# A fused embedding-lookup and two-layer feature-crossing tower on 8 cores: near factors and x1 in PSUM, a three-bank ring, and gathers issued two tiles earlier

## The chip, the cores and the metric

The kernel runs as one program on all 8 NeuronCores of one Trainium2 chip; each core does the same work on its own 64 of 512 examples, and nothing is exchanged. The metric is device time of the slowest core in microseconds, the median of several executions.

## The reference, cut to what matters

```python
e = stack([tbl_f[ids[:, f]] for f in range(39)], axis=1)   # 512 x 39 x 16, rows of 39 tables
x1 = relu(einsum('bhd,bmd,shm->bsd', e, e, W1) + b1)        # 128 maps
x2 = relu(einsum('bhd,bmd,shm->bsd', x1, e, W2) + b2)       # 128 maps
h = concatenate([x1.sum(-1), x2.sum(-1), dense_ctx], axis=1)
h = relu(h @ W_top1 + b_top1)
h = relu(h @ W_top2 + b_top2)
y = h @ W_top3
```

## The kernel before, in words

Each core has 64 examples times 16 features, 1024 columns, cut into 8 tiles of 128 columns. The tiles are grouped in five units of 1, 1, 2, 2 and 2 tiles (`UNIT_TILES`, L11), called units 0 to 4 here; "the fifth unit" is unit 4, tiles 6 and 7.

Gathers. GpSimd fetches the table rows by indirect DMA (L327 for the first two units, L334 for the others, five gathers for each unit of two tiles). The first two units are laid out on chip by small matmuls (L390, L399, L404). Of the other three units SyncE stores the gathered rows to a DRAM scratch (L271) and reads them back in two layouts: `near` (L287), the 40 fields repeated three times over 120 partitions, and `far` (L291), the fields shifted, in 7 pieces of 256 columns.

Layer 1 of a unit. VectorE multiplies `near` with each of the 7 pieces of `far` in place (`multiply_pairs`, L682); TensorE sums them with folded weights into the PSUM bank `x1_ps`, one accumulating matmul for each piece (`layer1`, L437). ScalarE then writes relu(x1) twice to SBUF, once rounded (`x1_hi`, L598) and once full (`x1`, L599); VectorE makes the rest `x1_lo` = x1 - x1_hi (`split_lo`, L687) and, later, the sums of x1 over the 16 features (`sum_x1`, L690).

Layer 2 of a tile. 39 fields in ten groups of four. For each group TensorE makes 128 x 512 products in one PSUM bank with three matmuls (hi*hi L472, hi*lo L473, lo*hi L477). Six groups of a tile in most tiles are of kind A: their banks are a ring `ya` of four, ScalarE multiplies each of the four 128-column pieces by its field (L612) into `prod` in SBUF, and GpSimd adds these up (L351). The others are of kind V: ring `yv` of three, VectorE multiplies and accumulates (L706, L709). The sum over all, `sum_x2` (L500, L506), is done by TensorE through an identity into one more bank of ring `ya`, then relu on ScalarE (L620). Since `layer2` of a group writes a bank again, TensorE waits until ScalarE has read what stood in it ring-length entries before (`wait_for_bank`, L451).

The order of the work is written out by hand. Layer 1 of unit u+1 is spread over the groups of unit u: `at` counts groups from the start of the unit (10 for each tile), `T_AT` places the transposes of `near` for the x0 scalars (`transpose_x0`, L429, which wait for the `near` DMA), `PAIRS_AT` the multiplications on VectorE, `L1_AT` the layer-1 matmuls, `RELU_AT` and `LO_AT` what follows. `GATHERS_BEHIND` says behind which addition (tile, number) of GpSimd a gather is issued.

At the start, while data come in, TensorE runs matmuls on a constant (`warm_up`, L384): 10, then after the first three gathers are issued 7, then, once the first layout is made, 1. At the end is a small dense network, called the MLP here (L517 to L537).

Of the kernel before, what the change touches and what calls it, by code (L numbers as in the profile page):

```python
# [6 lines left out]
P = 128  # L7
# [14 lines left out]
def build_tower(nc, dense_t, ids_base, table, routes, spread, w1_both, b_cin, w2_t, w_top1, b_top1,  # L22
# [37 lines left out]
    GM = 4  # L60
# [14 lines left out]
    V_RING, A_RING = 3, 4  # L75
# [28 lines left out]
    assert C1 == A_RING and C2 < V_RING and S == P  # L104
# [19 lines left out]
    with ctx:  # L124
# [37 lines left out]
        x1 = sb("x1", [S, NS])  # L162
# [21 lines left out]
        x1_ps = pb("x1_ps", [P, GM * S])  # L184
        x0_ps = x1_ps[:, 0:UN_MOST // P * FIELDS]
# [3 lines left out]
        far_ps = [[ya[t // FAR_PER_BANK][0:KR, t % FAR_PER_BANK * P:(t % FAR_PER_BANK + 1) * P] for t in range(KT)],  # L189
                  [(yv[V_RING - 1] if t < FAR_HEAD else x1_ps)[0:KR, t % FAR_HEAD * P:(t % FAR_HEAD + 1) * P]  # L190
                   for t in range(KT)]]
        h1_ps = [bank[:, 0:BATCH] for bank in ya]
# [188 lines left out]
        def _(pe):  # L381
# [25 lines left out]
            def lay_out_first():  # L407
                lay_out_near(0)
                warm_up(WARM_UPS[2])
                pe.wait_ge(near_set, 1)  # L410
                spread_far(0, 0, KT, FAR_PER_BANK)
                transpose_first(0)

            def lay_out_second(part):

                if part == 0:
                    pe.wait_ge(near_set, 2)
                    pe.wait_ge(x1_done, 1)
# [124 lines left out]
            warm_up(WARM_UPS[1])  # L543
            pe.wait_ge(routes_in, 16)
# [41 lines left out]
        def _(act):  # L586
# [7 lines left out]
            def relu_x1(u):  # L594
# [4 lines left out]
                nc.scalar.activation(x1[:, unit_cols(u)], out, ACT.Relu, bias=b1c).then_inc(x1_done, 1)  # L599
# [40 lines left out]

            copy_near(0)
# [7 lines left out]
            for tile in range(TILES):  # L649
# [3 lines left out]
                for g, n in groups:  # L653
                    at = (tile - UNIT_START[u]) * NG + g
                    if u + 1 < UNITS and at == X0_AT[u]:
                        copy_x0(u + 1)
                    if u + 1 < UNITS and at == RELU_AT[u]:
# [12 lines left out]
        def _(dve):  # L670
            def multiply_pairs(u, t):
# [5 lines left out]
                elif t == 0:  # L677
                    dve.wait_ge(near_in[u], 16 * KS)
                if u >= ON_CHIP and t in FAR_FIRSTS[u]:
                    dve.wait_ge(far_in[u][FAR_FIRSTS[u].index(t)], 16 * KS)  # L680
                factors = far[u][:, t, :] if u >= ON_CHIP else far_ps[u][t]
                nc.vector.tensor_tensor(far[u][:, t, :], near[u][:], factors, ALU.mult).then_inc(pairs_done, 1)  # L682

            def split_lo(u):
                dve.wait_ge(x1_done, u + 1)
                cols = unit_cols(u)
                nc.vector.tensor_tensor(x1_lo[:, cols], x1[:, cols], x1_hi[:, cols], ALU.subtract).then_inc(lo_done, 1)  # L687
# [187 lines left out]
```

## Time and profile before

| | us |
|---|---|
| median of the runs before | 117.98 |
| lowest, highest of them | 117.47, 119.76 |
| the profiled execution's own time | 117.74 |
| span of its slowest core (core 5) | 115.9 |
| spans of its cores 0 to 7 | 109.3, 113.3, 107.3, 115.4, 110.0, 115.9, 109.4, 109.3 |

The span runs from a core's first instruction to its last; the execution's time is 1.8 us longer than the longest span. Views of the trace give times in microseconds from the start of a core's span. PE is TensorE, PEld its weight load, DVE VectorE, ACT ScalarE, POOL GpSimd, SP SyncE. PEclk is the share of full TensorE clock that was granted: 1.00 is 2.4 GHz, 0.50 is 1.2 GHz.

### The profile page before, as it was taken

How to read it: one execution, taken by the hardware profiler on the slowest of the kernel's cores; microseconds unless marked ns; L12 is line 12 of the kernel's file. 1: busy time of each engine (PE TensorE's matmuls, PEld its weight loads, DVE VectorE, ACT ScalarE, POOL GpSimd, SP SyncE). 2: the span in 40 equal slices, each digit the busy share in tenths (PEclk: the TensorE clock that was granted, in tenths of full speed). 3: DMA queues.
4: the chain of work that ended last, by engine and by line, in shares of the span. 5: the costliest groups of instructions: out<-in, count | busy, mean ns of one | idle time of the engine just before them, and what ended most of it. 6: DMA issues, size and time to landing. Idle time of an engine off the chain costs nothing.

```text
span 115.9 us, 1691 instructions; the slowest of 8 cores (107.3 to 115.9 us)
## 1 busy us (share of the span) xinstructions
PE 106.8 (92%) x493; PEld 86.1 (74%) x493; DVE 69.9 (60%) x195; ACT 66.3 (57%) x222; POOL 70.3 (61%) x65
## 2 busy tenths in 40 slices
PE   5995899999999999689999999199999999999993
PEld 4883698876788787367886687079888878877891
DVE  0005384229954899939899867316692876866310
ACT  4000442467077996059873889444838888788321
POOL 1788041770988898404999999904736669848000
PEclk9999955555599999999999999967999999999999
DMA  3699994132552145000001000479800000000000
GB/s 27 141 201 236 259 287 168 17 22 35 156 157 20 28 128 188 7 6 0 3 3 15 8 6 6 68 211 216 223 3 3 0 3 0 0 0 0 6 0 0
DMA packets 9794, 8.27 MB, mean 71 GB/s; under 512 B 4745, under 2 KB 8713, under 8 KB 9785
## 3 DMA queue, kind: packets, MB, share of 16 engines
q1 hardware_dynamic: 9145, 8.00, 28.4%
q0 software_dynamic: 640, 0.17, 2.1%
q8 instruction: 4, 0.07, 0.2%
q14 instruction: 5, 0.04, 0.1%
HBM read 7.97 MB, written 0.20 MB: 70 GB/s over the span
## 4 chain that ended last, share of the span: by engine, by line
PE 58%; DMA 13%; POOL 11%; DVE 8%; issue 3%; ACT 3%; SPq 1%; POOLq 0%
POOL psum_g L351 8%; PE x_ps L437 8%; DMA routes_sb<-routes 7%; PE ya L472 7%; PE ya L473 6%; PE ya L477 6%; DVE far L682 5%; PE yv L472 5%; PE yv L477 5%; PE yv L473 5%; POOL rows L334 3%; DMA near<-x_scratch 3%; PE yv L390 3%; DMA rows<-table,ids_sb 2%; PE ya L399 2%
## 5 line engine op out<-in xcount | busy, mean ns | idle before, releaser
L612 ACT ACTIVATE prod<-ya,x 128x128 f32<-128x128 f32 x187 | 52.1, 382 | 15.7 <-PE ya L477 13.5
L351 POOL TENSOR_TENSOR psum_g<-psum_g,prod 128x512 f32<-128x512 f32 x29 | 37.6, 1298 | 10.1 <-ACT prod L612 7.8
L709 DVE SCALAR_TENSOR_TENSOR acc<-yv,x,acc 128x128 f32<-128x128 f32 x109 | 31.0, 342 | 9.4 <-PE yv L477 9.4
L472 PE MATMUL ya<-w_hi,x_hi 128*128 128x512 f32 (+1 forms) x47 | 22.3, 474 | 0.6 <-ACT x_hi L598 0.6
L682 DVE TENSOR_TENSOR far<-near,far 120x256 f32<-120x256 f32 x21 | 18.0, 891 | 5.9 <-DMA far<-x_scratch 5.9
L334 POOL DMA_INDIRECT rows<-table,ids_sb x15 | 15.3, 1018 | 6.9 <-PE x_ps L437 4.0
L473 PE MATMUL ya<-w_lo,x_hi 128*128 128x512 f32 (+1 forms) x47 | 19.4, 414 | 0.0
L477 PE MATMUL ya<-w_hi,x_lo 128*128 128x512 f32 (+1 forms) x47 | 19.4, 412 | 0.0
L437 PE MATMUL x_ps<-far,w1s 120*128 120x256 f32 (+1 forms) x70 | 17.9, 376 | 1.0 <-DVE far L682 1.0
L351 POOL TENSOR_TENSOR psum_g<-prod 128x512 f32<-128x512 f32 x8 | 10.7, 1332 | 13.2 <-ACT prod L612 13.1
L437 PEld LDWEIGHTS x_ps<-far,w1s 120*128 120x128 f32 x70 | 12.4, 217 | 4.5 <-DVE far L682 3.1
L472 PE MATMUL yv<-w_hi,x_hi 128*128 128x512 f32 (+1 forms) x33 | 14.9, 451 | 0.0
L473 PE MATMUL yv<-w_lo,x_hi 128*128 128x512 f32 (+1 forms) x33 | 13.3, 404 | 0.0
L477 PE MATMUL yv<-w_hi,x_lo 128*128 128x512 f32 (+1 forms) x33 | 13.3, 404 | 0.0
L472 PEld LDWEIGHTS ya<-w_hi,x_hi 128*128 128x128 f32 x47 | 9.5, 202 | 2.6 <-ACT x_hi L598 1.0
L477 PEld LDWEIGHTS ya<-w_hi,x_lo 128*128 128x128 f32 x47 | 9.4, 200 | 2.2
L384 PE MATMUL x_ps<-warm 128*128 128x256 f32 x36 | 9.9, 436 | 1.2 <-DVE warm L733 1.2
L473 PEld LDWEIGHTS ya<-w_lo,x_hi 128*128 128x128 f32 x47 | 9.3, 198 | 1.3
L384 PEld LDWEIGHTS x_ps<-warm 128*128 128x128 f32 x36 | 7.8, 222 | 2.6 <-DVE warm L733 1.2
L472 PEld LDWEIGHTS yv<-w_hi,x_hi 128*128 128x128 f32 x33 | 6.6, 200 | 1.6 <-issue 0.2
L473 PEld LDWEIGHTS yv<-w_lo,x_hi 128*128 128x128 f32 x33 | 6.7, 202 | 1.4
L477 PEld LDWEIGHTS yv<-w_hi,x_lo 128*128 128x128 f32 x33 | 6.6, 201 | 1.3
(71 smaller groups left out, 95.2 us busy)
## 6 DMA issues: line engine op xcount, KB each, us to landing
w<-w_t SPq DMA_DIRECT2D x4, 512.0 KB, 7.7
far<-x_scratch SPq DMA_DIRECT2D x9, 160.0 KB
far<-x_scratch SPq DMA_DIRECT2D x9, 120.0 KB
wt<-w_top SPq DMA_DIRECT2D x2, 512.0 KB, 6.1
w<-w_both SPq DMA_DIRECT2D x1, 840.0 KB, 8.4
w<-w_t SPq DMA_DIRECT2D x1, 448.0 KB, 9.4
near<-x_scratch SPq DMA_DIRECT2D x9, 40.0 KB
rows<-table,ids_sb POOLq DMA_INDIRECT x15, 2.6
```

The costliest lines, as they stand in the source:

```text
L334: nc.gpsimd.indirect_dma_start(out=rows[u][:, j * D:(j + 1) * D], out_offset=None, in_=table, in_offset=bass.IndirectOffsetOnAxis(ap=ids_s ...
L351: nc.gpsimd.tensor_tensor(out, before, pr[:, j + 1, :], ALU.add).then_inc(added, 1)
L384: nc.tensor.matmul(out, warm[:, 0:P], warm[:, 0:out.shape[1]], start=True, stop=True)
L390: last = nc.tensor.matmul(near_ps[u], picks[lo:hi, j].rearrange("p k m -> p (k m)"), masked[lo:hi, j].rearrange("p b d -> p (b d)"), start ...
L399: last = nc.tensor.matmul(far_ps[u][t], spread_sb[:, t, :], x0m, start=True, stop=True)
L437: last = nc.tensor.matmul(x1_ps[:, 0:UNIT_TILES[u] * P], w1s[:, t, :], far[u][:, t, :], start=(t == 0), stop=(t == KT - 1))
L472: nc.tensor.matmul(out, hi, w2_hi[:, cols], start=True, stop=False)
L473: nc.tensor.matmul(out, hi, w2_lo[:, cols], start=False, stop=False)
L477: nc.tensor.matmul(out, x1_lo[:, tile * P:(tile + 1) * P], w2_hi[:, cols], start=False, stop=True).then_inc(yv_full if KINDS[tile][g] == " ...
L612: last = nc.scalar.activation(prod[:, tile % PROD_BUFS, k, j * S:(j + 1) * S], bank[:, j * S:(j + 1) * S], ACT.Copy, scale=x0_scalar(tile, ...
L682: nc.vector.tensor_tensor(far[u][:, t, :], near[u][:], factors, ALU.mult).then_inc(pairs_done, 1)
L709: nc.vector.scalar_tensor_tensor(out=half, in0=y, scalar=x, in1=half, op0=ALU.mult, op1=ALU.add).then_inc(macs, 1)
```

## The change

Five things are changed together.

1. Near factors. The new PSUM bank `near_bank` takes a copy of `near` of units 2, 3 and 4 that ScalarE makes (`set_near`, at group `NEAR_AT` = 3 of the unit before, behind a wait for the `near` DMA and for the pairs of the unit before). VectorE's multiplication then has one operand in PSUM and one in SBUF, where it had two in SBUF.
2. x1. The full relu(x1) is written in place in `x1_ps` in PSUM and no longer to SBUF. `split_lo` and `sum_x1` read it there, and `sum_x1` is moved to directly behind `split_lo`. Whoever writes `x1_ps` next (`transpose_first(1)`, `transpose_x0`) waits for both.
3. The bank of `near_bank` is taken from ring `ya`, which has three banks instead of four.
4. For unit 2, the transposes, the multiplications and the layer-1 matmuls come one group earlier. Of the gathers of unit 4, two are moved to behind tile 1's additions and the others to tile 2's, where they stood at tiles 2 and 3.
5. Warm-up matmuls: 10, 5, then 2 behind the landing of the first gathered rows, 1 behind that of the second, and 1 after the first layout.

```diff
-    V_RING, A_RING = 3, 4
+    V_RING, A_RING = 3, 3
-    T_AT = [None, 4, 4, 4]
+    T_AT = [None, 3, 4, 4]
-    PAIRS_AT = [[0] * FAR_HEAD + [1] * (KT - FAR_HEAD), [5, 5, 6, 8, 8, 8, 8]] + [[5, 6, 7, 8, 9, 10, 11]] * 2
-    L1_AT = [[6, 6, 6, 6, 7, 7, 7], [7, 7, 8, 9, 9, 9, 9]] + [[9, 10, 11, 12, 13, 14, 15]] * 2
+    PAIRS_AT = [[0] * FAR_HEAD + [1] * (KT - FAR_HEAD), [4, 4, 5, 7, 7, 7, 7]] + [[5, 6, 7, 8, 9, 10, 11]] * 2
+    L1_AT = [[6, 6, 6, 6, 7, 7, 7], [6, 6, 7, 8, 8, 9, 9]] + [[9, 10, 11, 12, 13, 14, 15]] * 2
-    P1_AT = 5
+    NEAR_AT = [None, 3, 3, 3]
-    GATHERS_BEHIND = {(0, 0): 2, (0, 1): 1, (2, 0): 1, (2, 1): 1, (2, 2): 1, (3, 0): 1, (3, 1): 1}
+    GATHERS_BEHIND = {(0, 0): 2, (0, 1): 1, (1, 0): 1, (1, 1): 1, (2, 0): 1, (2, 1): 1, (2, 2): 1}
-    WARM_UPS, WARM_COLS = (10, 7, 1), 256
+    WARM_UPS, WARM_COLS = (10, 5, 2, 1, 1), 256
...
-        x1 = sb("x1", [S, NS])
...
+        near_bank = pb("near_bank", [P, GM * S])
...
             def transpose_x0(u):
                 pe.wait_ge(near_in[u], 16 * KS)
-                pe.wait_ge(x1_done, u)
+                pe.wait_ge(lo_done, u)
+                pe.wait_ge(p1_done, u)
...
             warm_up(WARM_UPS[1])
+            for j in range(2):
+                pe.wait_ge(rows_first_in[j], 16)
+                warm_up(WARM_UPS[2 + j])
...
-                nc.scalar.activation(x1[:, unit_cols(u)], out, ACT.Relu, bias=b1c).then_inc(x1_done, 1)
+                nc.scalar.activation(out, out, ACT.Relu, bias=b1c).then_inc(x1_done, 1)
...
+            def set_near(u):
+
+                act.wait_ge(near_in[u], 16 * KS)
+                act.wait_ge(pairs_done, (u if u > ON_CHIP else 1) * KT)
+                nc.scalar.copy(near_bank[0:KR, 0:UNIT_TILES[u] * P], near[u][:]).then_inc(near_set, 1)
...
-                factors = far[u][:, t, :] if u >= ON_CHIP else far_ps[u][t]
-                nc.vector.tensor_tensor(far[u][:, t, :], near[u][:], factors, ALU.mult).then_inc(pairs_done, 1)
+                if u < ON_CHIP:
+                    near_of, far_of = near[u][:], far_ps[u][t]
+                else:
+                    near_of, far_of = near_bank[0:KR, 0:UNIT_TILES[u] * P], far[u][:, t, :]
+                nc.vector.tensor_tensor(far[u][:, t, :], near_of, far_of, ALU.mult).then_inc(pairs_done, 1)
...
                         if at == LO_AT[u]:
                             split_lo(u + 1)
+                            sum_x1(u + 1)
```

Three places show what the engines' programs now hold. First VectorE in tile 1, before: the accumulations of tile 1's first two V groups (L709; two L706 stand ahead of them), the sum of x1 of unit 1 (p_t at L690), and the seven multiplications for unit 2 (far) with the accumulations of the other two V groups among them.

```order
L709 SCALAR_TENSOR_TENSOR acc<-yv,x,acc 128x128 x6
L690 TENSOR_REDUCE p_t<-x 128x8
L682 TENSOR_TENSOR far<-near,far 120x256 x2
L709 SCALAR_TENSOR_TENSOR acc<-yv,x,acc 128x128 x4
L682 TENSOR_TENSOR far<-near,far 120x256 x5
L709 SCALAR_TENSOR_TENSOR acc<-yv,x,acc 128x128 x3
```

The same place in the changed kernel, shown on into the work at tile 2's start; L698 is the multiplication, L731 the sum of tile 0's x2, L703 the rest x1_lo of unit 2, L707 the sum of its x1.

```order
L726 SCALAR_TENSOR_TENSOR acc<-yv,x,acc 128x128 x6
L698 TENSOR_TENSOR far<-near_bank,far 120x256 x3
L726 SCALAR_TENSOR_TENSOR acc<-yv,x,acc 128x128 x4
L698 TENSOR_TENSOR far<-near_bank,far 120x256 x4
L726 SCALAR_TENSOR_TENSOR acc<-yv,x,acc 128x128 x3
L731 TENSOR_REDUCE p_t<-x 128x8
L703 TENSOR_TENSOR x_lo<-x_ps,x_hi 128x256
L707 TENSOR_REDUCE p_t<-x_ps 128x16
```

Three of the seven multiplications now stand ahead of the next group's accumulations and four behind it, and the sum of x1 has left this place and follows L703.

Second, GpSimd from tile 1's first addition on, before. A row without psum_g as an input is the first addition of a tile; L334 is a gather.

```order
L351 TENSOR_TENSOR psum_g<-prod 128x512
L351 TENSOR_TENSOR psum_g<-psum_g,prod 128x512 x4
L351 TENSOR_TENSOR psum_g<-prod 128x512
L334 DMA rows<-table,ids_sb 128x16
L351 TENSOR_TENSOR psum_g<-psum_g,prod 128x512
L334 DMA rows<-table,ids_sb 128x16
L351 TENSOR_TENSOR psum_g<-psum_g,prod 128x512
L334 DMA rows<-table,ids_sb 128x16
L351 TENSOR_TENSOR psum_g<-psum_g,prod 128x512 x2
L351 TENSOR_TENSOR psum_g<-prod 128x512
L334 DMA rows<-table,ids_sb 128x16
```

And in the changed kernel.

```order
L351 TENSOR_TENSOR psum_g<-prod 128x512
L334 DMA rows<-table,ids_sb 128x16
L351 TENSOR_TENSOR psum_g<-psum_g,prod 128x512
L334 DMA rows<-table,ids_sb 128x16
L351 TENSOR_TENSOR psum_g<-psum_g,prod 128x512 x3
L351 TENSOR_TENSOR psum_g<-prod 128x512
L334 DMA rows<-table,ids_sb 128x16
L351 TENSOR_TENSOR psum_g<-psum_g,prod 128x512
L334 DMA rows<-table,ids_sb 128x16
L351 TENSOR_TENSOR psum_g<-psum_g,prod 128x512
L334 DMA rows<-table,ids_sb 128x16
```

Unit 4's five gathers begin behind tile 1's first addition and the last of them stands behind tile 2's third; it stood behind tile 3's second.

Third, ScalarE in unit 2 before: the x1 activations of unit 2, tile 1's relu, and the products up to the copy of the x0 scalars (L590).

```order
L598 ACTIVATE x_hi<-x_ps,b_sb 128x256
L599 ACTIVATE x<-x_ps,b_sb 128x256
L612 ACTIVATE prod<-ya,x 128x128 x12
L590 COPY x<-x_ps 128x80
L612 ACTIVATE prod<-ya,x 128x128 x4
```

And in the changed kernel, where L650 is the copy into the bank.

```order
L603 ACTIVATE x_hi<-x_ps,b_sb 128x256
L604 ACTIVATE x_ps<-x_ps,b_sb 128x256
L617 ACTIVATE prod<-ya,x 128x128 x8
L650 COPY near_bank<-near 120x256
L617 ACTIVATE prod<-ya,x 128x128 x4
L595 COPY x<-x_ps 128x80
L617 ACTIVATE prod<-ya,x 128x128 x4
```

One copy of 256 columns is new, between the products of the second and the third A group.

## Rows read from the trace of the kernel before

**Rows 1.** Windows, TensorE, core 5: stretch, its length and busy time, PEclk, DMA share, GB/s.

```profile
20.95:36.61 15.66, 15.66 (x62) 0.66 0.36 73
36.61:49.77 13.16, 11.64 (x53) 1.00 0.30 81
49.77:58.05 8.28, 8.28 (x41) 1.00 0.02 3
58.05:69.14 11.09, 11.01 (x50) 1.00 0.09 7
69.14:81.69 12.55, 9.85 (x41) 0.86 0.58 128
81.69:91.90 10.21, 10.21 (x50) 1.00 0.19 50
...
108.69:115.90 7.21, 5.29 (x45) 1.00 0.01 2
```

**Rows 2.** The same view of core 0.

```profile
17.01:27.82 10.81, 10.81 (x63) 1.00 0.44 93
27.82:43.41 15.59, 12.19 (x54) 0.98 0.43 107
43.41:54.48 11.07, 11.07 (x41) 0.72 0.02 3
```

**Rows 3.** The same view of core 1, its start and its end.

```profile
0.00:18.17 18.17, 15.93 (x77) 1.00 0.83 205
104.85:113.30 8.45, 6.63 (x45) 0.71 0.01 2
```

**Rows 4.** The same view of core 5, around its first layout.

```profile
7.00:10.21 3.21, 3.21 (x16) 1.00 0.99 189
...
14.60:20.95 6.35, 6.35 (x30) 0.50 0.64 203
```

**Rows 5.** Timeline, core 5, TensorE: start, length, what, [idle before, what ended it].

```profile
12.03 1.07 PE L390 MATMUL yv<-masked,picks 128*120 128x128 f32 x6 [1.66 <-DVE masked L743]
```

**Rows 6.** Timeline, core 1, the same instructions.

```profile
12.17 1.07 PE L390 MATMUL yv<-masked,picks 128*120 128x128 f32 x6 [1.03 <-issue]
```

**Rows 7.** Instructions of line L682, core 5: min/median/max ns.

```profile
L682 DVE TENSOR_TENSOR far<-near,far x21: 408/730/1987, 40.9 to 85.9; 120x256 f32<-120x256 f32 x21
L682 DVE TENSOR_TENSOR far<-near,ya x7: 280/281/289, 14.5 to 16.1; 120x128 f32<-120x128 f32 x7
```

**Rows 8.** Timeline, core 0, end of tile 1, one engine after the other.

```profile
35.97 6.12 DVE L682 TENSOR_TENSOR far<-near,far 120x256 f32<-120x256 f32 x5
...
36.30 5.51 POOL L351 TENSOR_TENSOR psum_g<-psum_g,prod 128x512 f32<-128x512 f32 x4
...
38.04 0.60 PE L437 MATMUL x_ps<-far,w1s 120*128 120x256 f32 x2
...
42.14 0.70 PE L437 MATMUL x_ps<-far,w1s 120*128 120x256 f32 x2 [0.71 <-DVE far L682]
```

**Rows 9.** Who waited for whom, core 0, TensorE: total us, times, longest.

```profile
PE ya L477 <- DVE x_lo L687: 0.7, 1, 0.7
```

**Rows 10.** Timeline, core 5: two gathers, the later the last of unit 4, and its first use.

```profile
59.89 0.96 POOL L334 DMA_INDIRECT rows<-table,ids_sb  x1 [0.16 <-POOL psum_g L351]
...
67.59 0.96 POOL L334 DMA_INDIRECT rows<-table,ids_sb  x1 [0.16 <-POOL psum_g L351]
...
75.51 0.31 PE L429 MATMUL x_ps<-routes_sb,near 40*128 40x40 f32 x2 [2.70 <-DMA near<-x_scratch]
```

**Rows 11.** Timeline, core 5, tile 2: ScalarE's products of group 5 and relu, and TensorE's group 8.

```profile
49.62 0.47 ACT L599 ACTIVATE x<-x_ps,b_sb 128x256 f32<-128x256 f32 x1
...
54.73 1.17 ACT L612 ACTIVATE prod<-ya,x 128x128 f32<-128x128 f32 x4
...
56.58 0.40 PE L472 MATMUL ya<-w_hi,x_hi 128*128 128x512 f32 x1
```

**Rows 12.** Landings of the first gathered rows (tile rows_first), core 5; the first two are issued at 3.11 and 4.47.

```profile
DMA to landing us min/median/max: 5.9/6.9/8.0
```

More of the change, by code:

```diff
@@ L103, in build_tower @@
     DENSE = dense_t.shape[0]
-    assert C1 == A_RING and C2 < V_RING and S == P
+    assert C1 == A_RING + 1 and C2 < V_RING and S == P
     ring_a = []
@@ L188, in build_tower @@
         FAR_PER_BANK = 2
-        far_ps = [[ya[t // FAR_PER_BANK][0:KR, t % FAR_PER_BANK * P:(t % FAR_PER_BANK + 1) * P] for t in range(KT)],
+        far_ps = [[(ya + [near_bank])[t // FAR_PER_BANK][0:KR, t % FAR_PER_BANK * P:(t % FAR_PER_BANK + 1) * P] for t in range(KT)],
                   [(yv[V_RING - 1] if t < FAR_HEAD else x1_ps)[0:KR, t % FAR_HEAD * P:(t % FAR_HEAD + 1) * P]
                    for t in range(KT)]]
-        h1_ps = [bank[:, 0:BATCH] for bank in ya]
+        h1_ps = [bank[:, 0:BATCH] for bank in ya + [near_bank]]
         h2_ps = [bank[:, 0:BATCH] for bank in yv[0:C2]]
@@ L408, in lay_out_first @@
                 lay_out_near(0)
-                warm_up(WARM_UPS[2])
+                warm_up(WARM_UPS[4])
                 pe.wait_ge(near_set, 1)
@@ L417, in lay_out_second @@
                     pe.wait_ge(near_set, 2)
-                    pe.wait_ge(x1_done, 1)
+                    pe.wait_ge(lo_done, 1)
+                    pe.wait_ge(p1_done, 1)
                     transpose_first(1)
@@ L656, in _ @@
                         copy_x0(u + 1)
+                    if u + 1 < UNITS and at == NEAR_AT[u]:
+                        set_near(u + 1)
                     if u + 1 < UNITS and at == RELU_AT[u]:
@@ L677, in multiply_pairs @@
                 elif t == 0:
-                    dve.wait_ge(near_in[u], 16 * KS)
+                    dve.wait_ge(near_set, u + 1)
                 if u >= ON_CHIP and t in FAR_FIRSTS[u]:
                     dve.wait_ge(far_in[u][FAR_FIRSTS[u].index(t)], 16 * KS)
-                factors = far[u][:, t, :] if u >= ON_CHIP else far_ps[u][t]
-                nc.vector.tensor_tensor(far[u][:, t, :], near[u][:], factors, ALU.mult).then_inc(pairs_done, 1)
+                if u < ON_CHIP:
[3 more added lines that the diff above has]
+                nc.vector.tensor_tensor(far[u][:, t, :], near_of, far_of, ALU.mult).then_inc(pairs_done, 1)
             def split_lo(u):
@@ L686, in split_lo @@
                 cols = unit_cols(u)
-                nc.vector.tensor_tensor(x1_lo[:, cols], x1[:, cols], x1_hi[:, cols], ALU.subtract).then_inc(lo_done, 1)
+                nc.vector.tensor_tensor(x1_lo[:, cols], x1_ps[:, 0:UNIT_TILES[u] * P], x1_hi[:, cols],
+                                        ALU.subtract).then_inc(lo_done, 1)
             def sum_x1(u):
                 nc.vector.tensor_reduce(p1_t[:, UNIT_START[u] * TB:(UNIT_START[u] + UNIT_TILES[u]) * TB],
-                                        x1[:, unit_cols(u)].rearrange("s (b d) -> s b d", d=D), AX,
+                                        x1_ps[:, 0:UNIT_TILES[u] * P].rearrange("s (b d) -> s b d", d=D), AX,
                                         ALU.add).then_inc(p1_done, 1)
@@ L759, in _ @@
             split_lo(0)
+            sum_x1(0)
             split_w2_lo(2)
```

2 lines of the change are left out of this document (removed).

## The prediction

> **What bounds the kernel now.** I read the spans of the eight cores first, as the metric is the slowest: six lie between 107.3 and 113.3 us and two at 115.4 and 115.9. So there are two questions, what a typical core spends and what the slowest spends on top. Then I cut core 5 (slowest) and core 0 (typical) into tiles, each stretch from the first layer-2 matmul of a tile to that of the next [rows 1, 2]. The reader is to see that TensorE is busy through nearly all of it: a tile without layer-1 work takes 8.28 us, one with it 10.21, at full clock. What is longer is loss, and there are four kinds.
>
> First, core 5's clock. From 14.60 to 20.95 the granted clock is 0.50, the 1.2 GHz level, and tile 0 runs at 0.66 and takes 15.66 us where core 0 takes 10.81 at 1.00 [rows 1, 2, 4]. What TensorE did before: it sat idle 1.66 us until 12.03, since the rows and routes came late [rows 5]. Core 1 got its data as late (12.17), was idle 1.03 us, and its clock stayed at 1.00 to tile 0's start at 18.17 [rows 3, 6].
>
> Second, the end of tile 1. On core 0 tile 1 takes 15.59 us with 12.19 busy [rows 2]. The timeline shows VectorE in its five multiplications for unit 2 for 6.12 us, while GpSimd adds for 5.51 us in the same stretch; TensorE's layer-1 matmuls follow at that pace (idle 0.71 ahead of the last, two more like it between) [rows 8]. The instruction view says the multiplication takes 408 ns at best, 730 in the median, 1987 at worst [rows 7]: they are the same 120x256 elements, and it is the long ones that lie beside GpSimd's additions. Those with one operand in PSUM, 120x128, are 280 to 289 ns all seven, though GpSimd works in part of that stretch too [rows 7]. After this starved stretch core 0's clock is 0.72 in tile 2, which takes 11.07 us where core 5 at 1.00 takes 8.28 [rows 1, 2].
>
> The Trainium skill (page "SBUF — State Buffer", section "Who interferes with whom") has it that a VectorE instruction with two SBUF inputs contends with a GpSimd instruction that reads SBUF, and one with at most one SBUF input does not. By that rule both groups of [rows 7] come out as they do, so the trace agrees.
>
> Third, the gathers of unit 4. The last is issued at 67.59 on core 5, its `near` is used at 75.51 after 2.70 us of idle TensorE [rows 10], and tile 4 takes 12.55 us at a clock of 0.86 [rows 1].
>
> Fourth, smaller: at tile 1's start TensorE waits 0.7 us for x1_lo on core 0 [rows 9].
>
> **The change part by part.** The sum is made on core 5's span of 115.9 us in the profiled execution.
>
> Warm-ups. Fifteen are done about one pair earlier than the seventeen, then TensorE waits for the first rows. One costs 0.40 us at full clock (8 in 3.21, two records each [rows 4]). The first gather is issued at 3.11 and lands up to 8.0 us later, at 11.1; the second, from 4.47 with the median 6.9, at 11.4 [rows 12]. Two more until 11.9 and the last until about 12.3 to 12.4, where the layout began at 12.03: +0.4 us. Bounds: 0, where the layout's own inputs are later, and +1.2, three warm-ups behind a late landing. What they give: the idle just ahead of the layout, 1.66 us, shrinks to nothing, with another before the landings in its place, and one more warm-up is run. I take it that core 5 then behaves as core 1 did, full clock to tile 0's start at 18.17 and through tile 0. That is 20.95 - 18.17 = 2.8, and 15.66 - 10.81 = 4.85: -7.6 us.
>
> Tile 1. The multiplications: seven at about 0.41 us instead of five in 6.12 and two before them. Three stand one group earlier and four behind the next accumulations, 1.6 us of work, so VectorE is ahead of TensorE and the end is TensorE's. A layer-1 matmul of TensorE's own pace costs 0.32 us: tile 5 has six more of them than tile 2 and takes 10.21 against 8.28 [rows 1]. So the last four take 1.3 us from 38.04 on, with the drain of the last done at about 39.7 instead of 42.84 [rows 8]: -3.1 on core 0. x1_lo without contention is done before TensorE asks: -0.7 [rows 9], and about 0.2 more since the sum of x1 no longer stands ahead of it. So 15.59 becomes 11.7. Core 5, already at 13.16, gets to the same: -1.5. Cost of one multiplication from PSUM: between 408 (uncontended) and 730 (the median of all 21; nothing relieved) [rows 7]; I take 408, the nearest row being the 128-column ones, which cost with PSUM what others cost from SBUF.
>
> Tile 2. Core 0's 11.07 becomes 8.28; core 5's is 8.28 already: 0 for core 5, -2.8 on a core like 0.
>
> Tile 3. Core 5's 11.09 is 0.9 over tile 5's 10.21 [rows 1]; three of its layer-1 matmuls wait for contended multiplications: -0.9.
>
> Tile 4. The fifth gather goes out behind tile 2's third addition. In the order it moves up past four additions; the gather that stands at its new place in the trace is issued at 59.89, 7.7 us earlier. Against the 2.70 us wait that is enough, also for ScalarE, whose new copy waits for the same DMA two groups earlier, some 1.2 us: -(12.55 - 8.28) = -4.3, of which 2.7 is the wait and 1.6 the half clock behind it. What is queued behind that copy on ScalarE are products; 7.7 - 2.7 - 1.2 leaves 3.8 us of room. What is late next: nothing of unit 4, but GpSimd carries two more gathers of 0.96 us and their gaps, 2.3 us, in tile 1. On core 0 its additions there end at 41.8; they would end near 43.4, less what contention gave back, and TensorE asks for that sum two thirds into tile 2, 5.5 us after a start near 39.5, at 45.0: hidden by 1.6 us.
>
> The three-bank ring. TensorE needs the bank of three A entries before. In tile 2 of core 5 group 8's matmuls start at 56.58 and would need group 5's products, which end at 54.73 + 1.17 = 55.9; the new copy ahead of them, which I price like an activation of 256 columns, 0.47, moves this to 56.4 [rows 11]. 0.2 is left, and a hand-over takes about that. This is the tightest place of a tile and comes in the first tile of three units: 0.1 each, taken as +0.3 us; bounds 0 and 0.47 for each of the six tiles 0 to 5, 2.8.
>
> At no cost: relu in place (0.47 us as now, ScalarE idle around it), the wait of the transposes for two more signals (the two instructions end more than two groups ahead of them), and the sum of x1, moved into VectorE's idle time.
>
> Sum: 115.9 + 0.4 - 7.6 - 1.5 - 0.9 - 4.3 + 0.3 = 102.3 us. A core like 0, span 109.3, gets 109.3 + 0.3 - 3.9 - 2.8 and about 2 from tiles 4 and 5, some 101. The cores then lie close together, and the slowest is likely to be one that has something left. Core 1 ran the MLP at a clock of 0.71 in 8.45 us against core 5's 7.21 [rows 1, 3]: +1.2. That makes 103.5. The execution's time is 1.8 above the span, 105.3, on the scale of 117.74; the median of the runs shown is 0.24 above that, which I leave out.
>
> **The rivals.**
>
> (A) The early fall stays on some core. For it: the idle is moved, not removed; the gap after fifteen warm-ups is as long as that of before, just earlier, and what is added is one warm-up. Against: the layout is no longer the first thing after idleness. Price: up to 7.6 us as on core 5, half of it where it ends sooner. 102.3 + 1.8 + 3.8 to 7.6 = 107.9 to 111.7, middle 109.8.
>
> (B) The multiplication is not relieved, so the change doesn't do what it says. Against it are [rows 7], but there the PSUM operand was the other factor. Tiles 1 and 3 and the clock in tile 2 stay; only the start and tile 4 gain. A core like 1, 113.3, loses about 3.4 with the gathers: 109.9, time 111.7.
>
> (C) GpSimd becomes late: with 2.3 us more in tile 1 and 3 gathers in tile 2 the additions reach `sum_x2` after TensorE. The 1.6 us cover is then gone, and 1 to 2 us are lost at one or two places: 107.
>
> (D) Slower than before. The mechanism is the ring: with three banks TensorE stops for ScalarE at each double A group, and these stops keep the clock at the lower level. It decides once stops are long enough for that: core 5's tile 0 shows the price, 15.66 against 10.81, 1.45 times [rows 1, 2]. Over tiles 2 to 5, 37 us by the above, that is +16.6: 105.3 + 16.6 = 121.9. For it: the 0.2 us margin. Against: in the trace ScalarE is ahead at every other group by 0.7 us or more, and TensorE at the lower clock would be slow enough to never stop.
>
> **How the numbers follow.** The forecast 105.3 has 0.62 (its own range 102.8 to 107.2), (A) 0.20, (B) 0.05, (C) 0.10, (D) 0.03. The low end is a core like 0 as the slowest, 101 + 1.8, less 0.3 for the ring: 102.5. The high end 110.0 takes in (C) and the middle of (A); outside lie the rest of (A), (B), (D), and a little below. A measurement of this kernel tells about 2% from no change: under 115.6 is faster. (A), (B) and (C) are all under it, so faster 0.95; same 0.02 for a mild form of (D), slower 0.03.
>
> **What would show it.** Right: the multiplications of unit 2 to 4 at 400 to 450 ns all, also beside additions; tile 1 near 11.7 us on every core; tile 2 at 8.3 with a clock of 1.00; no wait for `near` of unit 4 on TensorE; tile 4 at 8.3; layer-2 matmuls waiting for products at most 0.1 us at a place; warm-up records between 11 and 12.4 us on the cores with late rows and no stretch at 0.50 before tile 1. Wrong: long multiplications, a wait of `sum_x2` for GpSimd, many short waits for products, or a start at 20 us or later with a clock of 0.50.

## The result, and the profile after

The changed kernel takes 106.59 us (median; 104.93 to 108.68), the kernel before beside it 117.72 (117.24 to 119.76). The ratio is 0.8855, 95% interval 0.8593 to 0.9117: faster by over 2%. Ratios here are of each kernel's fast executions alone (for the changed kernel 104.93 and one of 103.56 that is not in its median), so they differ from the quotient of the medians and leave out most executions with a long stretch at a low clock. The profiled execution took 104.93 us, with a slowest span of 103.1 (the forecast: 105.3 and 103.5).

First the spans of all cores, changed kernel, with the mean granted clock:

```profile
core 0: 101.2 us, clock 0.996
core 1: 103.1 us, clock 0.978
...
core 4: 100.9 us, clock 1.000
core 5: 102.8 us, clock 0.976
...
core 7: 100.5 us, clock 1.000
```

Six cores lie within 1.1 us, and the two longer ones, cores 1 and 5, each have a stretch at a lower clock. The windows of core 5, TensorE, one for each tile (stretch, length, busy time, PEclk, DMA share, GB/s), answer to [rows 1]:

```profile
0.00:18.32 18.32, 16.31 (x79) 1.00 0.85 203
18.32:29.14 10.82, 10.82 (x62) 1.00 0.30 45
29.14:40.80 11.66, 11.10 (x54) 1.00 0.43 86
40.80:49.06 8.26, 8.26 (x41) 1.00 0.39 104
49.06:59.27 10.21, 10.21 (x50) 1.00 0.18 30
59.27:67.42 8.15, 8.15 (x41) 1.00 0.80 214
67.42:77.64 10.22, 10.22 (x50) 1.00 0.06 14
...
94.41:102.83 8.42, 6.61 (x45) 0.71 0.01 2
```

Length and busy time are equal in every tile but tile 1, where 0.56 us is left. Against [rows 1] core 5 gains 2.63 at the start, 4.84 in tile 0, 1.50 in tile 1, 0.02 in tile 2, 0.88 in tile 3 and 4.40 in tile 4, and loses 1.21 in the MLP: 13.1 in all, its span goes from 115.9 to 102.8. Tiles 1 to 7 take the same time within 0.02 us on all eight cores, where in the kernel before tile 1 took 13.16 on core 5 and 15.59 on core 0 [rows 1, 2].

The multiplications on core 5 (min/median/max ns, first and last start) answer to [rows 7]:

```profile
L698 DVE TENSOR_TENSOR far<-near_bank,far x21: 411/415/424, 33.2 to 70.7; 120x256 f32<-120x256 f32 x21
L698 DVE TENSOR_TENSOR far<-near,ya x6: 279/280/286, 14.8 to 15.8; 120x128 f32<-120x128 f32 x6
```

The long ones are gone: 424 ns at most where it was 1987, and the median has become what the minimum was. The timeline of core 5 in tile 1, VectorE, then GpSimd, then TensorE (start, length, what; in brackets idle time before and what ended it), answers to [rows 8]:

```profile
35.71 1.41 DVE L698 TENSOR_TENSOR far<-near_bank,far 120x256 f32<-120x256 f32 x4
39.41 0.87 DVE L726 SCALAR_TENSOR_TENSOR acc<-yv,x,acc 128x128 f32<-128x128 f32 x3 [2.28 <-PE yv L479]
...
35.99 1.29 POOL L351 TENSOR_TENSOR psum_g<-prod 128x512 f32<-128x512 f32 x1
...
40.81 4.17 POOL L351 TENSOR_TENSOR psum_g<-psum_g,prod 128x512 f32<-128x512 f32 x3
...
37.82 1.03 PE L439 MATMUL x_ps<-far,w1s 120*128 120x256 f32 x4
...
46.25 0.60 PE L502 MATMUL ya<-eye_sb,psum_g 128*128 128x128 f32 x4
```

The last four multiplications end at 37.12, beside a GpSimd addition, and the last layer-1 matmuls start at 37.82 with no wait: VectorE is now ahead of TensorE. GpSimd, with two more gathers, is done with tile 1's additions at 44.98, and TensorE asks for them at 46.25: 1.3 us of cover.

What TensorE waited for on core 5, whole span (total us, times, longest), against the waits for `masked`, `far` and `near` of before:

```profile
PE x_ps L384 <- DVE warm L750: 1.2, 1, 1.2
PE x_ps L384 <- DMA rows_first<-table,ids_sb: 0.8, 1, 0.8
PE ya L474 <- ACT x_hi L603: 0.6, 1, 0.6
```

Core 1, the slowest, fell to the 1.2 GHz level early. TensorE's and ScalarE's timelines around the first layout, and the clock of the stretch that follows (windows):

```profile
11.63 1.01 PE L390 MATMUL yv<-masked,picks 128*120 128x128 f32 x6
12.56 0.70 PE L384 MATMUL x_ps<-warm 128*128 128x256 f32 x2
13.87 1.57 PE L399 MATMUL ya<-near,spread_sb 40*120 40x128 f32 x12 [0.60 <-ACT near L644]
...
13.55 0.27 ACT L644 COPY near<-yv 120x128 f32<-120x128 f32 x1 [11.52 <-PE yv L390]
...
16.60:20.10 3.50, 3.50 (x15) 0.51 0.44 135
```

ScalarE's copy of the first `near` factors starts 1.92 us after the layout's first matmul; on six of the eight cores it starts after 1.04 to 1.30. TensorE stands 0.60 us for it, and the clock falls from 16.6 to 20.1. There is no wait ahead of the layout here, the thing the new warm-ups were to remove.

### The profile page after: what moved, and what is told of

The parts are those of the page before. It is cut to its first block, busy times and chain, and to the rows that moved or that the text cites. A ratio compares the mean times of both kernels' runs of the same rounds, so it can differ in the third digit from the quotient of the medians.

```text
span 103.1 us, 1702 instructions; the slowest of 8 cores (100.5 to 103.1 us)
## 1 busy us (share of the span) xinstructions
PE 98.8 (96%) x495; PEld 81.6 (79%) x495; DVE 58.7 (57%) x195; ACT 66.3 (64%) x225; POOL 69.9 (68%) x65
## 4 chain that ended last, share of the span: by engine, by line
PE 92%; ACT 4%; issue 2%; DVE 0%
PE ya L474 11%; PE x_ps L439 11%; PE ya L479 10%; PE ya L475 10%; PE x_ps L384 10%; PE yv L474 7%; PE yv L475 7%; PE yv L479 7%; PE yv L390 3%; PE ya L502 3%; ACT prod L617 2%; PE yv L532 2%; PE ya L399 2%; PE ya L508 1%; PE x_ps L495 1%
## 5 line engine op out<-in xcount | busy, mean ns | idle before, releaser
L617 ACT ACTIVATE prod<-ya,x 128x128 f32<-128x128 f32 x187 | 51.9, 389 | 11.7 <-PE ya L479 8.3
L334 POOL DMA_INDIRECT rows<-table,ids_sb x15 | 15.1, 1006 | 5.1 <-PE x_ps L439 2.2
L475 PE MATMUL ya<-w_lo,x_hi 128*128 128x512 f32 (+1 forms) x47 | 18.5, 394 | 0.0
L479 PE MATMUL ya<-w_hi,x_lo 128*128 128x512 f32 (+1 forms) x47 | 18.5, 394 | 0.0
L439 PE MATMUL x_ps<-far,w1s 120*128 120x256 f32 (+1 forms) x70 | 16.4, 350 | 0.0
L474 PE MATMUL yv<-w_hi,x_hi 128*128 128x512 f32 (+1 forms) x33 | 14.1, 428 | 0.0
L475 PE MATMUL yv<-w_lo,x_hi 128*128 128x512 f32 (+1 forms) x33 | 12.6, 382 | 0.0
L479 PE MATMUL yv<-w_hi,x_lo 128*128 128x512 f32 (+1 forms) x33 | 12.6, 382 | 0.0
L384 PE MATMUL x_ps<-warm 128*128 128x256 f32 x38 | 11.3, 465 | 1.2 <-DVE warm L750 1.2
L384 PEld LDWEIGHTS x_ps<-warm 128*128 128x128 f32 x38 | 8.9, 239 | 2.9 <-DVE warm L750 1.2
L698 DVE TENSOR_TENSOR far<-near_bank,far 120x256 f32<-120x256 f32 x21 | 8.0, 416 | 0.0
L723 DVE TENSOR_SCALAR acc<-yv,x 128x128 f32<-128x128 f32 x16 | 4.9, 347 | 4.4 <-PE yv L479 2.6
```

The source lines that it names most:

```text
L334: nc.gpsimd.indirect_dma_start(out=rows[u][:, j * D:(j + 1) * D], out_offset=None, in_=table, in_offset=bass.IndirectOffsetOnAxis(ap=ids_s ...
L384: nc.tensor.matmul(out, warm[:, 0:P], warm[:, 0:out.shape[1]], start=True, stop=True)
L439: last = nc.tensor.matmul(x1_ps[:, 0:UNIT_TILES[u] * P], w1s[:, t, :], far[u][:, t, :], start=(t == 0), stop=(t == KT - 1))
L474: nc.tensor.matmul(out, hi, w2_hi[:, cols], start=True, stop=False)
L475: nc.tensor.matmul(out, hi, w2_lo[:, cols], start=False, stop=False)
L479: nc.tensor.matmul(out, x1_lo[:, tile * P:(tile + 1) * P], w2_hi[:, cols], start=False, stop=True).then_inc(yv_full if KINDS[tile][g] == " ...
```

## The experiments

Two questions: which part gives what, and what decides the early fall. They ran on four chips. "Before beside it" is the kernel before on the same chip. Medians of different chips aren't a fair comparison, so tile times and ratios carry the argument. A tile's time is that of the cores without a fall of the clock in it.

**Which part of tile 1.** Three parts are undone, one at a time.

Near factors from SBUF again:

```diff
-                    near_of, far_of = near_bank[0:KR, 0:UNIT_TILES[u] * P], far[u][:, t, :]
+                    near_of, far_of = near[u][:], far[u][:, t, :]
```

> The changed kernel with one thing undone: the multiplications of units 2 to 4 take near from SBUF again, so both operands are in SBUF; ScalarE's copy into near_bank, its wait and the three-bank ring stay. If it is the contention with GpSimd that made them long: 120x256 multiplications go from a median of 417 ns back to 700 or more with a worst of 1300 or more, tile 1 from 11.67 us to about 14 to 15, tile 3 from 10.21 to about 10.8, and on several cores the clock falls to 0.50 in tile 2 (from 8.26 to 9.7 to 11 us): slowest core about 106 to 108, time 108 to 111. If it was the order of the groups (one group earlier) that brought the gain of tile 1: the multiplications may be long, but tile 1 stays under 12.3 us and the time within 2 us of the changed kernel.

Measured: 108.62 us (107.12 to 112.61; before beside it 115.55). Tile 1 takes 12.92, tile 3 11.1, tile 2 8.26 at a clock of 1.00. Core 2:

```profile
L698 DVE TENSOR_TENSOR far<-near,far x21: 406/1090/2172, 32.4 to 73.2; 120x256 f32<-120x256 f32 x21
```

So, undone alone, the operand's place is worth 1.25 us in tile 1 and 0.88 in tile 3, and its absence alone doesn't bring back the fall in tile 2.

The same, with GpSimd's additions replaced by small memsets (the sums of the kind A products are left out):

```diff
-                nc.gpsimd.tensor_tensor(out, before, pr[:, j + 1, :], ALU.add).then_inc(added, 1)
+                nc.gpsimd.memset(asked[:, at:at + 1], 0.0).then_inc(added, 1)
...
```

> Leaves out GpSimd's additions of the products (each is a memset of one element that only signals), and reads near from SBUF as the run before; psum_g is zero. If the partner in the contention is GpSimd's addition: all 21 multiplications of 120x256 with both operands in SBUF take 405 to 430 ns, as with an operand in PSUM, and tile 1 is 11.7 us. If two operands in SBUF are long by themselves, or other traffic (DMA, ScalarE's writes) lengthens them: median over 500 ns still.

Measured: 106.34, a single execution. Core 2:

```profile
L702 DVE TENSOR_TENSOR far<-near,far x21: 410/417/445, 33.2 to 70.8; 120x256 f32<-120x256 f32 x21
```

The multiplications read both operands from SBUF and still take 417 ns in the median and 445 at most, and tile 1 takes 11.67. The long ones need both, two SBUF operands and GpSimd's additions beside them. The Trainium skill (page "SBUF — State Buffer", section "Who interferes with whom") has it that a VectorE instruction with two SBUF inputs contends with a GpSimd instruction that reads SBUF, and not with one that only writes it, as a memset does. By that rule, the trace agrees.

x1 written to SBUF and read there, as before:

```diff
-                nc.scalar.activation(out, out, ACT.Relu, bias=b1c).then_inc(x1_done, 1)
+                nc.scalar.activation(x1[:, unit_cols(u)], out, ACT.Relu, bias=b1c).then_inc(x1_done, 1)
...
```

> The changed kernel with the full x1 in SBUF again (split_lo has two SBUF operands, sum_x1 reads SBUF, right behind it as now). By my sum: TensorE waits for x1_lo at tile 1's start for up to 0.7 us and tile 1 takes 12.2 to 12.5 instead of 11.67; elsewhere x1_lo is early; time +0.5 to +1. If moving sum_x1 away was all of it: tile 1 within 0.2 us of 11.67 and the time the same.

Measured: 106.26 (105.61 to 107.72; before beside it 115.55); tile 1 takes 12.62 to 12.67, 1.0 more. Core 2, VectorE's timeline and TensorE's wait:

```profile
28.65 1.55 DVE L704 TENSOR_TENSOR x_lo<-x,x_hi 128x128 fp32r<-128x128 f32 x1
...
PE ya L480 <- DVE x_lo L704: 0.7, 1, 0.7
```

The subtraction takes 1.55 us, where in the changed kernel it takes 0.27, and the 0.7 us wait of [rows 9] is back.

1.25 and 1.0 leave 1.65 of the 3.9 us. Is that the order, which has unit 2's work one group earlier?

```diff
-    T_AT = [None, 3, 4, 4]
+    T_AT = [None, 4, 4, 4]
-    PAIRS_AT = [[0] * FAR_HEAD + [1] * (KT - FAR_HEAD), [4, 4, 5, 7, 7, 7, 7]] + [[5, 6, 7, 8, 9, 10, 11]] * 2
+    PAIRS_AT = [[0] * FAR_HEAD + [1] * (KT - FAR_HEAD), [5, 5, 6, 8, 8, 8, 8]] + [[5, 6, 7, 8, 9, 10, 11]] * 2
-    L1_AT = [[6, 6, 6, 6, 7, 7, 7], [6, 6, 7, 8, 8, 9, 9]] + [[9, 10, 11, 12, 13, 14, 15]] * 2
+    L1_AT = [[6, 6, 6, 6, 7, 7, 7], [7, 7, 8, 9, 9, 9, 9]] + [[9, 10, 11, 12, 13, 14, 15]] * 2
```

> The changed kernel with the second block's transposition, multiplications and layer-1 matmuls put back where the kernel before has them in tile 1 (one group later); both operands stay in PSUM. The change took 3.9 us from tile 1; operand in PSUM is worth 1.25 of it and x1 in PSUM 1.0 (each undone alone). Theory 1, that the remaining 1.65 is the earlier order's own: tile 1 takes 13.0 to 13.6 here, and the median is 107.9 to 108.5 us. Theory 2, that the order is worth little by itself and the three act together (x1_lo comes in time only if all are there, so that each one undone alone shows less than its share): tile 1 takes 11.7 to 12.3, the median is 106.5 to 107.3.

Measured: 104.90 (104.61 to 105.39; before beside it 114.82), ratio 0.9254, interval 0.9155 to 0.9352. Tile 1 takes 11.68, so the order is worth 0.02 us. Theory 1 is refuted; theory 2 had the tile, and the median lies under both. Then both operands in SBUF, in the new order (the edits of the first and the third together):

> The changed kernel with both operands read from SBUF by VectorE again (near factors of the later units, and x1), in the new order, with the new places of the gathers, three ring banks and new warm-ups. Theory 1, that tile 1's two operand parts add up: tile 1 takes 13.8 to 14.2, tile 3 11.1 to 11.4, tile 2 8.3 with no fall of the clock, and the median is 109 to 110.5 us; then the order's own part is 15.6 - 14.0 = 1.6. Theory 2, that a tile 1 this long stops TensorE long enough for the clock to fall in tile 2 as in the kernel before: granted clock 0.50 in tile 2 on three or more cores, tile 2 at 10 to 12, the median at 111 to 113.5.

Measured: 111.20 (110.07 to 112.11; before beside it 114.82), ratio 0.9798, interval 0.9634 to 0.9962. Tile 1 takes 16.2, not 14.0: the two parts undone together cost 4.5 us, alone 1.25 and 1.0. The sum of theory 1 is refuted, and with the old order the kernel before has only 15.59 [rows 2]. Theory 2 is right on the clock: in the profile four of the eight cores fall in tile 2. Core 6 and core 2 (windows, tiles 1 and 2):

```profile
28.38:44.54 16.16, 12.68 (x54) 0.98 0.47 114
44.54:55.62 11.08, 11.08 (x41) 0.72 0.07 7
...
27.56:43.77 16.21, 12.71 (x53) 1.00 0.43 106
43.77:52.04 8.27, 8.27 (x41) 1.00 0.03 3
```

Why together they cost double is in the timelines of core 2, first with `near` alone in SBUF, then with both there:

```profile
36.64 3.22 DVE L698 TENSOR_TENSOR far<-near,far 120x256 f32<-120x256 f32 x4
...
36.97 0.96 POOL L334 DMA_INDIRECT rows<-table,ids_sb  x1 [0.15 <-POOL psum_g L351]
37.95 1.29 POOL L351 TENSOR_TENSOR psum_g<-psum_g,prod 128x512 f32<-128x512 f32 x1
39.39 0.97 POOL L334 DMA_INDIRECT rows<-table,ids_sb  x1 [0.16 <-POOL psum_g L351]
```

```profile
37.14 5.31 DVE L699 TENSOR_TENSOR far<-near,far 120x256 f32<-120x256 f32 x4
...
37.04 1.28 POOL L352 TENSOR_TENSOR psum_g<-psum_g,prod 128x512 f32<-128x512 f32 x1
38.48 0.97 POOL L335 DMA_INDIRECT rows<-table,ids_sb  x1 [0.16 <-POOL psum_g L352]
39.47 4.12 POOL L352 TENSOR_TENSOR psum_g<-psum_g,prod 128x512 f32<-128x512 f32 x3
```

In the first the four multiplications run from 36.64 to 39.86 beside one whole addition and two gathers, in 3.22 us. In the second they run from 37.14 to 42.45 with additions from 37.04 to 38.32 and from 39.47 on, in 5.31 us. With x1_lo late as well, VectorE comes to the four multiplications 9.6 us after tile 1's start instead of 8.3, and GpSimd's work beside them is another; that this shift is the whole reason isn't shown. What a contended operation costs depends on what stands beside it, so these parts have no price of their own. The two gathers in this place are those that the change itself moved to tile 1; on GpSimd they stand where the kernel before has additions.

**The gathers.** Unit 4's gathers back at their old additions:

```diff
-    GATHERS_BEHIND = {(0, 0): 2, (0, 1): 1, (1, 0): 1, (1, 1): 1, (2, 0): 1, (2, 1): 1, (2, 2): 1}
+    GATHERS_BEHIND = {(0, 0): 2, (0, 1): 1, (2, 0): 1, (2, 1): 1, (2, 2): 1, (3, 0): 1, (3, 1): 1}
```

> The changed kernel with unit 4's gathers where they were (behind additions of tiles 2 and 3). By my sum: the last gather is issued some 8 us later, TensorE and ScalarE wait for near of unit 4 in tile 4 for 2 to 5 us on every core (the tiles ahead are now faster, GpSimd as slow as before), tile 4 takes 11 to 13 us instead of 8.15, and its end at half clock on some; time 109 to 112. If the gathers were hidden anyway once GpSimd is free of contention: tile 4 stays at 8.2 to 9 us and the time within 1 us of the changed kernel.

Measured: 110.61 (107.77 to 113.62; before beside it 115.55). Core 7, the wait, and tile 4:

```profile
PE x_ps L431 <- DMA near<-x_scratch: 2.8, 1, 2.8
...
59.08:71.73 12.65, 9.82 (x41) 0.87 0.48 104
```

Tile 4 takes 10.1 to 13.3 us, on six of the eight cores with the clock at 0.50 for 3.4 us within it. The place of the gathers is worth 2.0 to 5.1 us on a core, in one step with the clock.

**The ring.** The kernel before with a ring of three banks:

```diff
-    V_RING, A_RING = 3, 4
+    V_RING, A_RING = 3, 3
...
```

> The kernel before with three banks in ring A and the fourth spare. If three banks cost something: TensorE waits for products, 0.1 to 0.5 us at several places a tile, +0.6 to +3 us. If they cost nothing, as I took it but for 0.3 us: tile times on a core at full clock are within 0.1 us of before, and the time is the same.

Measured: 115.81 (114.85 to 118.26), ratio 1.0034, interval 0.9833 to 1.0235; tiles 0, 1 and 3 take 10.82, 15.57 and 11.09 on core 0, as before. The fourth bank did nothing for the kernel before. With the new copy on ScalarE beside three banks, the changed kernel's TensorE has no wait for products on any core either.

**The warm-ups.** The changed kernel with 10, 7 and 1 as before, and the kernel before with 10, 5, 2, 1 and 1:

```diff
-    WARM_UPS, WARM_COLS = (10, 5, 2, 1, 1), 256
+    WARM_UPS, WARM_COLS = (10, 7, 1), 256
...
```

> The changed kernel with the warm-up matmuls of before (10, 7, 1, none behind the rows). If the new ones keep the clock: of the profiled cores one to three show 0.50 before tile 1 with tile 0's start past 20 us, and the slowest core is at 104 to 110, time 106 to 112, clearly above the changed kernel. If the early fall is a matter of when data come and the new warm-ups do nothing: the same share of cores falls as in the changed kernel and the times agree within 1.5 us; cores without a fall start tile 0 about 0.3 us earlier than with the new ones.

> The kernel before with the new warm-ups alone. If they are worth the 7.6 us of my sum on the slowest core: no core starts tile 0 past 19 us, the slowest core is one with the fall in tile 2 and late gathers, 110 to 113.5, time 112 to 115, 2 to 5% faster than before. If they do nothing: 117 to 118.5, some core at 115 or more with a clock of 0.50 before tile 1.

Measured: the first 106.16 (104.30 to 107.90; before beside it 117.55), ratio 0.9119, interval 0.8921 to 0.9317; no core of the profile falls early. The second 114.61 (113.67 to 116.81), ratio 0.9966, interval 0.9801 to 1.0131; core 6, whose layout was the earliest (10.53), falls from 14.4 to 21.2. So there is no clear effect of the warm-ups' new places. The second's median is 2.9 us under that beside it (117.55), from four executions against eleven, with a ratio near 1, so a gain of some size is neither shown nor excluded. What is refuted is that they keep every core from an early fall.

Counting the early falls in the profiles of the eleven kernels that have one idle matmul behind the layout (the kernels before and after among them, the three that follow not): old warm-ups 3 of 24 cores, new ones 8 of 64. What the fallen cores have in common is another thing. The copy of `near` starts over 1.2 us after the layout's first matmul on 27 of the 88 cores, and 10 of the 11 falls are among these; among the 61 others there is one, core 5 of the kernel before, with its 1.66 us of idle time [rows 5].

So what lets the clock fall, TensorE's standing or something that also makes the copy late? Three runs. First a small idle matmul of 64 columns behind each of the first six layer-1 matmuls of unit 0:

```diff
                 layer1(0, t)
+                if t < KT - 1:
+                    warm_up(1, yv[1][:, 0:64])
```

> The changed kernel with a 64-column idle matmul into a free bank behind each but the last of the first unit's seven layer-1 matmuls, where TensorE waits for VectorE. If early falls of the clock come of too little work of TensorE there: no core shows 0.50 before tile 1, the start of tile 0 moves by 0 to +0.5 us, and the median goes from about 106.5 to 104.5, with the highest under 106. If the early fall is not touched by it: one core of eight still falls in some runs and the time is 0 to 0.6 us longer.

Measured: 110.44 (105.78 to 112.25; before beside it 117.55), ratio 0.9237, interval 0.9059 to 0.9415. From the first layer-1 matmul to the next layout it now takes 3.09 us (core 0) where it took 1.76 (changed kernel, core 4), and two cores of the profile are at 0.50 for 10.3 us, longer than in any other profile but that of core 5 of the kernel before. Idle work there doesn't help.

Then the copy on VectorE, just ahead of its multiplications:

```diff
-            copy_near(0)
             for c in range(W2_HEAD):
...
+                    if t == 0 and u == 0:
+                        dve.wait_ge(near_full, 1)
+                        nc.vector.tensor_copy(near[0][:], near_ps[0]).then_inc(near_set, 1)
```

> The changed kernel, but the first unit's near factors are copied out of PSUM by VectorE just ahead of its multiplications, instead of by ScalarE. Theory 1, that the clock falls early because ScalarE's first copy starts late and TensorE stands between layout and spreading: the copy starts at most 1.3 us after the first layout matmul on every core, no core has granted clock 0.50 before tile 1 (1 in 8 of cores had it before), and the median of the runs is 105 to 106.5 us, 0 to 1.5 below the changed kernel's 106.6. Theory 2, that the late copy has nothing to do with ScalarE (the matmuls' end reaches any engine late, or the fall comes from something else): one or two cores still fall in the profile, with starts of tile 0 at 19.4 or later, and the median stays at 106 to 107. The copy itself on VectorE should cost within 0.1 us of what it costs on ScalarE.

Measured: 106.25 (103.43 to 106.68; before beside it 114.82). The profiled execution has no early fall and took 103.43. But on three cores VectorE's copy is late too: it starts 1.47 to 1.77 us after the layout's first matmul, where the other five start it after 1.04. Core 3:

```profile
11.81 1.01 PE L390 MATMUL yv<-masked,picks 128*120 128x128 f32 x6
12.74 0.70 PE L384 MATMUL x_ps<-warm 128*128 128x256 f32 x2
13.15 1.04 ACT L630 CAST w_hi<-w 128x1024 fp32r<-128x1024 f32 x1 [1.55 <-issue]
13.58 0.29 DVE L687 COPY near<-yv 120x128 f32<-120x128 f32 x1 [2.55 <-PE yv L390]
```

ScalarE, with no part in the copy now, also stands for 1.55 us at that time, with no releaser in the trace. The six runs show the rest by the mean clock of each core. 3.4 us at 0.50 in a span of some 103 make it 0.983, 6.9 us make it 0.967, and a fall in the MLP 0.972 to 0.979. Counting those below 0.972 or from 0.980 to 0.990 as early falls, there are 6 of 48 here, once more one in eight (and 4 of 40 with the changed kernel, 4 of 32 with the old order, 7 of 32 with x1 in SBUF; a short fall with a drop just ahead of the span's end, as core 1's 0.978 above, escapes this count). So theory 1 has fallen: the copy is late on another engine too, and the falls go on.

Last, the idle matmuls where TensorE stands, four instead of one between layout and spreading:

```diff
-    WARM_UPS, WARM_COLS = (10, 5, 2, 1, 1), 256
+    WARM_UPS, WARM_COLS = (10, 5, 2, 1, 4), 256
```

> The changed kernel with four idle matmuls of 256 columns instead of one between the first unit's layout and its spreading, where TensorE stood for 0.60 us (core 1, changed kernel) or 0.98 (core 1, old order) ahead of a fall of the clock. Three more take about 3 x 0.43 = 1.3 us of TensorE, of which 0.25 covers the wait for the copy that is there on every core: the spreading begins about 1.0 us later (2.6 us after the layout begins, against 1.56), also where the copy is late by up to 1.0. Theory 1, that standing there is what lets the clock fall: no core has granted clock 0.50 before tile 1, the spans lie within 1.5 us of one another around 102 to 103.5, and the runs are close together (within 1 us) at 104.5 to 105.5. Theory 2, that the fall does not hang on TensorE's standing there (the idle matmuls behind layer 1's matmuls did not prevent it): one or two of the eight cores fall again, and the median is 107 to 108, 1 over the changed kernel's.

Measured: 105.50, and all six runs within 105.11 to 105.91 (before beside it 116.51), ratio 0.9273, interval 0.9134 to 0.9412. Core 3, one of three with a late copy:

```profile
11.55 1.00 PE L390 MATMUL yv<-masked,picks 128*120 128x128 f32 x6
12.48 1.99 PE L384 MATMUL x_ps<-warm 128*128 128x256 f32 x8
14.41 0.80 PE L399 MATMUL ya<-near,spread_sb 40*120 40x128 f32 x5
...
13.29 0.27 ACT L644 COPY near<-yv 120x128 f32<-120x128 f32 x1 [11.26 <-PE yv L390]
```

The copy starts 1.74 us after the layout's first matmul, but TensorE goes through, and no core of the profile falls early. By the same count over all six runs there is no early fall in 48 cores: every mean clock under 0.99 is 0.972 to 0.978, four of them at 0.977 or 0.978, where a short one could hide. The four kernels counted above have 21 in 152 cores; at that rate the chance of none in 48 is (131/152)^48, 0.1%, if the cores fall independently of one another. Nor is this a chip without early falls. The kernel before beside it has 7 of its 88 cores at mean clocks of 0.911 to 0.927, and in the three profiles of that kernel and its two variants no core without an early fall is under 0.948. So this speaks strongly for theory 1 and against theory 2: with that wait filled, the clock stays. The length of the stop alone doesn't decide it. With the old warm-ups, core 5 of the changed kernel stood 1.09 us there and kept its clock. With `near` in SBUF, core 5 stood 0.18 us and lost it. And core 5 of the kernel before, which fell longest, didn't stand there at all. The bridge costs 1.3 us on every core (tile 0 begins 7.2 us after the layout, against 5.9), so it makes the runs even and not clearly faster: the changed kernel's own reach from 103.56 to 108.68, those with the copy on VectorE from 103.43 to 106.68, on other chips.

## Why the prediction came out as it did, step by step

The number was 0.4 us off the profiled execution and 1.3 off the median. Its steps did less well than its sum, and some of the agreement is luck. In the sum the slowest core has no early fall and a low clock in the MLP, 103.5; the slowest core measured, 103.1, has an early fall and the MLP in 7.2 us. In the executions of 106.39, 106.79 and 108.68 us the slowest core's mean clock of 0.952 to 0.967 shows a longer fall, and the one of 103.56 has none.

*The warm-ups, +0.4 - 7.6.* The size is right, core 5 gained 7.5 us in start and tile 0. The step that failed is the one that credited it to the warm-ups: "I take it that core 5 then behaves as core 1 did". With the old warm-ups no core of the changed kernel's profile falls early (other executions have cores at mean clocks of 0.952 to 0.967), with the new ones core 1 does, and the kernel before with the new ones has a ratio of 0.9966. What the runs showed in its place: early falls came on 11 of 88 cores, about one in eight, with old warm-ups and new. The kernel before had two such cores in the execution that I read, one of them with an uncommonly long fall, and the sum was made on that one. A difference between two cores of one execution was taken for the effect of a cause. So the whole change's gain, 11.1 us by the medians here, holds some of this chance too.

*Tile 1, to 11.7.* Right as a sum: 11.66. The mechanism is right as well: with `near` in SBUF and no additions beside, nothing is long. Its split, 3.1 for the multiplications and 0.9 for x1_lo and the sum of x1, can't be confirmed, as the parts aren't additive (1.25, 1.0, together 4.5). "Three stand one group earlier", on which the step leaned, is worth 0.02. The price of a multiplication from PSUM, 408 taken, was 415.

*Tile 2, 8.28; tile 3, -0.9; tile 4, -4.3.* Measured 8.26, -0.88 and -4.40, and the runs with near factors from SBUF and with the old gathers show the causes named for tiles 3 and 4. For tile 2, the fall came back only with both operands in SBUF, and then on four of eight cores.

*The ring, +0.3.* Mis-sized: 0.0. TensorE waits for no products in tiles 0 to 7, and the kernel before is as fast with three banks. Rival (D) needed these stops and they aren't there.

*The MLP at a lower clock, +1.2.* Measured 1.2, on core 5 (8.42 at a clock of 0.71 against 7.21 [rows 1]), though the slowest core is another, core 1. That core 5 had this fall in the execution read is chance again: in the profiles 17 of 112 cores have it.

*The rivals.* (A) came true in a small form. Core 1 fell for 3.5 us; its tile 0 begins at 19.56 and takes 0.2 longer, where core 4, whose layout begins in the same moment, begins it at 17.57: 2.2 us, where 3.8 to 7.6 were priced. Outside the profile a price of that size came too: the execution of 108.68 us has core 1 at 106.9 with a mean clock of 0.952. Its chance, 0.20 for "some core", was too low: one in eight for each of eight cores makes it the common case. The warm-ups were no reason against it. (B) is refuted by 424 ns at most. (C) had its cover nearly to the number: 1.3 us against 1.6. (D) is refuted.

What stays open is why the copy is late on about a third of the cores: in the profiles ScalarE or VectorE starts up to 1.6 us after TensorE's last layout matmul has ended, and nothing in the trace stands between. Whether the engine is late or the signal to it can't be told from it. From 11 to 14.5 us on core 1 of the changed kernel the DMA view has packets of the two data queues only and none of the instruction queues, so a fetch of instructions doesn't show as the reason there. Why one late core falls and the next doesn't (10 of 27) isn't settled either.

## What to carry to other kernels

Before a difference between two cores of one execution is credited to an edit, undo the edit alone and count how often the thing happens over all cores and runs: here a clock fall with a rate of one in eight looked like a cure. Where two engines contend for SBUF, one operand in PSUM takes the whole penalty away (at most 424 ns, against 1987 before and 2172 with that alone undone), but undo the parts together as well as alone, since one late instruction moves the others against each other. And where TensorE must stand for a small copy early on, idle matmuls in just that wait kept the clock here, at a price of 1.3 us on every core; behind layer 1's matmuls they did harm, and ahead of the layout they had no clear effect.

## What the runs showed of the hardware that was not expected

- One multiplication can stall for longer than one addition lasts: a 120x256 one that takes 406 ns at best took up to 2172 ns, 1.77 us more, beside additions of 1.3 us each.
- In the changed kernel with the old warm-ups, two cores of one die, 2 and 3, had a granted clock of neither 0.50 nor 1.00 for 7.4 us (windows, core 2):

```profile
31.50:38.90 7.40, 7.40 (x32) 0.81 0.36 77
```

  Tile 1 took 12.72 on these two instead of 11.66, and the die's other two cores stayed at 1.00. The Trainium skill (page "TensorE: Matmul & The Clock Gate", section "Seeing it yourself") has it that a whole die with three cores in dense matmuls is held at 13/16 of the full clock while the load lasts. The level agrees. The extent agrees in one profile only, that of the small idle matmuls on the same chip: there all four cores of this die are at 0.81, for 4.8 to 8 us from about 32 us on. The duration doesn't agree: all eight cores run matmuls nearly without a pause and are granted 1.00 through most of this profile, and no stretch at 0.81 is in any of the other twelve.
- The clock fell for most of the MLP on 17 of the 112 cores in the profiles, in ten of the fourteen kernels, and then the MLP takes 8.2 to 8.8 us instead of 7.2.
